# ScalarE normalises the tokens, the router's logits are formed without a transposed copy, and the start of the attention layer is reordered

## The diff under test

ScalarE normalises the tokens of all three layers with one activation, x times `rstd` plus `shift`, where VectorE forms `shift` = -mean times rstd. The logits are formed token by token, with the tile as the stationary operand and 32 columns (high and low router weights), and VectorE adds the two parts; the second product over `pick`, its load and the copies `lT` are gone. The logits of the first half and a row of `warm` matmuls come before the transposes of the second half (8 `warm` in the second feed-forward layer as before, 16 in the first, which had none there). The router's first two parts follow the second low part at once, and its exponential comes before the third Gelu. In attention the statistics of the first half are split over two late units of the feed-forward layer, the transposes and both `make_b` products come before the first projection, the 16 `warm` matmuls are gone, the keys and the rotary part of the second half move in part into the first steps of the loop, and ScalarE's exponential table is asked for ahead of the stretch. Other places of PSUM are used where this asks for it.

```diff
-        def tr_ps(t):
-            return ps[3][:, t % 2, 0:D]
-
-        LOGITS = ps[3][:, 0, 0:NT * E_RT]
-
-        first_pair_ps = [ps[3][:, 0, :], ps[3][:, 1, :], ps[0][:, 0, :],
-                         ps[1][:, 0, :], ps[1][:, 1, :], ps[2][:, 1, :]]
+        def tr_ps(t, l=None):
+            return ps[0 if l == 1 and t >= HT else 3][:, t % 2, 0:D]
+
+        LOGITS = ps[1][:, 0, 0:NT * 2 * E_RT]
+
+        first_pair_ps = [ps[3][:, 1, :], ps[3][:, 0, :], ps[2][:, 0, :],
+                         ps[3][:, 1, :], ps[3][:, 0, :], ps[2][:, 1, :]]
 
...
-                def logits_T(half):
-
-                    w = slice(half * HALF, (half + 1) * HALF)
-                    for c in range(NC):
-                        for n, v in enumerate((xT_hi, xT_lo)):
-                            ins = nc.tensor.matmul(ps[3][0:2 * E_RT, half, :],
-                                                   wr_st[:, c, :, :].rearrange("p a e -> p (a e)"), v[:, c, w],
-                                                   start=(c == n == 0), stop=(c == n == 1))
-                    ins.then_inc(s["lT_done"], 1)
+                def logits(half):
+
+                    for t in range(half * HT, (half + 1) * HT):
+                        for c in range(NC):
+                            for n, v in enumerate((xT_hi, xT_lo)):
+                                ins = nc.tensor.matmul(LOGITS[:, t * 2 * E_RT:(t + 1) * 2 * E_RT],
+                                                       v[:, c, t * P:(t + 1) * P],
+                                                       wr_st[:, c, :, :].rearrange("p a e -> p (a e)"),
+                                                       start=(c == n == 0), stop=(c == n == 1))
+                    ins.then_inc(s["logits_done"], 1)
 
 
...
                 pe.wait_ge(ln[2 * f]["xlo_ready"], HT)
                 shared_up(0)
                 shared_up(1)
+                pe.wait_ge(wr_split, 1)
                 if f == 1:
-
-                    warm(WARM // 2, ps[0][:, 0, 0:P])
+                    pe.wait_ge(x_attn, NT)
+                logits(0)
+                warm(WARM // 2 if f else WARM, ps[0][:, 0, 0:P])
                 norm_T(2 * f, HT, NT)
                 pe.wait_ge(ln[2 * f]["xlo_ready"], NT)
-                pe.wait_ge(wr_split, 1)
-                logits_T(0)
-                logits_T(1)
+                logits(1)
                 shared_up(2)
                 down(0, 0, FIRST[0][0])
-
-                pe.wait_ge(s["lT_ready"], 2)
-                for t in range(NT):
-                    ins = nc.tensor.matmul(LOGITS[:, t * E_RT:(t + 1) * E_RT], lT[0:2 * E_RT, t * P:(t + 1) * P],
-                                           pick[0:2 * E_RT, :], start=True, stop=True)
-                ins.then_inc(s["logits_done"], 1)
                 shared_up(3)
                 down(1, 1, FIRST[1][0])
                 for n in range(2):
...
                     pe.wait_ge(w_cut[f], 2 * E_SH + 2)
                     pe.wait_ge(s["gelu_done"], n + 3)
                     up(n, E_SH, n)
+                    if n == 0:
+                        pe.wait_ge(s["lm_ready"], 1)
                     down(n + 2, n, FIRST[n + 2][0])
 
...
                     if h % 8 == 7:
                         ins.then_inc(a_done, 1)
-                pe.wait_ge(fs[0]["x_done"], in_x(NU - 1))
+
                 def unit(u, par, out):
 
...
+                pe.wait_ge(fs[0]["x_done"], in_x(NU - 1))
                 make_b(0)
-                norm_T(1, 0, HT)
+                pe.wait_ge(fs[0]["x_done"], in_x(NU))
+                make_b(1)
                 pe.wait_ge(kvq_split, 1)
                 project(0)
-                pe.wait_ge(fs[0]["x_done"], in_x(NU))
-                make_b(1)
-                pe.wait_ge(alo_ready, 2)
-                warm(WARM, ps[2][:, 1, 0:P])
+                pe.wait_ge(kr_ready, 1)
                 norm_T(1, HT, NT)
 
-                pe.wait_ge(ln[1]["xlo_ready"], NT)
                 pe.wait_ge(staged, 1)
                 pe.wait_ge(cq_ready, 1)
-                unit(1, 0, first_pair_ps[1])
-                unit(0, 0, first_pair_ps[0])
-                pe.wait_ge(kr_ready, 1)
-                unit(2, 0, first_pair_ps[2])
+                for u in (1, 0, 2):
+                    unit(u, 0, first_pair_ps[u])
                 project(1)
                 pe.wait_ge(ql_done, 2)
                 pe.wait_ge(klo_ready, 1)
...
                 for u in (4, 5, 3):
                     unit(u, 0, first_pair_ps[u])
 
...
                 for u in (4, 5, 3):
                     unit(u, 0, first_pair_ps[u])
 
-                pe.wait_ge(kk_ready, 2)
                 for t in range(NT):
                     ins = nc.tensor.transpose(ps[2][:, 0, t * DL:(t + 1) * DL], kk[0:DL, t * P:(t + 1) * P],
                                               ident[0:DL, 0:DL])
                 ins.then_inc(v_done, 1)
-                pe.wait_ge(qn_done, 4)
-                pe.wait_ge(qc_done, 2)
                 scores(1, 0)
-                pe.wait_ge(v_ready, 1)
-                pe.wait_ge(klo_ready, 2)
 
                 def values_when_ready(p, s, first, more):
                     pe.wait_ge(clip_done, clipped(p, s))
                     if diagonal(s):
                         pe.wait_ge(mask_done, masked(p, s))
+                    if s == 0 and first:
+                        pe.wait_ge(v_ready, 1)
                     if s == 0 and not first:
                         pe.wait_ge(zT_ready, 2 * p - 1)
                     if s == KB and not first:
...
+            def normalise_tokens(l, half):
+
+                sc.wait_ge(ln[l]["shift_ready"], half + 1)
+                for t in range(half * HT, (half + 1) * HT):
+                    if t >= HT:
+                        sc.wait_ge(ln[l]["xT_done"], t - HT + 1)
+                    nc.scalar.activation(xn[:, t % HT, :], x[:, t, :], ACT.Identity, bias=shift[:, t:t + 1],
+                                         scale=rstd[:, t:t + 1]).then_inc(ln[l]["xn_ready"], 1)
...
                 high(1, 1)
+                normalise_tokens(2 * f, 1)
                 norm_hi(2 * f, 1)
-                for half in range(2):
-                    sc.wait_ge(s["lT_done"], half + 1)
-                    nc.scalar.copy(lT[0:2 * E_RT, half * HALF:(half + 1) * HALF], ps[3][0:2 * E_RT, half, :]
-                                   ).then_inc(s["lT_ready"], 1)
+                sc.wait_ge(s["lm_ready"], 1)
+                nc.scalar.activation(r_e[:], r_l[:], ACT.Exp).then_inc(s["e_ready"], 1)
                 for n in range(2 * E_SH):
 
                     sc.wait_ge(s["mlo_done"], n + 1)
                     gelu(n + 2, n)
                     high(n + 2, n)
-                    if n == 1:
-                        sc.wait_ge(s["lm_ready"], 1)
-                        nc.scalar.activation(r_e[:], r_l[:], ACT.Exp).then_inc(s["e_ready"], 1)
+
                 def routed(i, last):
...
-                for k in range(2):
+                def a_high(k):
...
+                nc.scalar.activation(table[:, 0:1], ident[:, 0:1], ACT.Exp).then_inc(table_used, 1)
+                normalise_tokens(1, 0)
+                a_high(0)
+                norm_hi(1, 0)
+                a_high(1)
                 take_b(0)
-                norm_hi(1, 0)
-                queries_high(0)
                 take_b(1)
                 sc.wait_ge(alo_ready, 2)
                 sc.wait_ge(qr_split, 3)
                 stage(0, 0)
                 stage(1, 1)
+                normalise_tokens(1, 1)
+                queries_high(0)
                 norm_hi(1, 1)
+                nope(0, 0, first_pair_ps[0])
                 keys_high(0)
-                nope(0, 0, first_pair_ps[0])
                 high(0, 0, 0)
                 high(1, 1, 0)
                 queries_high(1)
-                keys_high(1)
                 expo(0, 0)
                 nope(0, 1, first_pair_ps[3])
-                high(2, 2, 0)
                 sc.wait_ge(v_done, 1)
                 nc.scalar.copy(vv[:], ps[2][:, 0, :].rearrange("p (t w) -> p t w", w=DL)).then_inc(v_ready, 1)
-                high(3, 3, 0)
                 expo(1, 1)
 
                 def slot(p, par, s, more):
...
                         elif not first:
                             sc.wait_ge(add_done, added(p - 1, NS + before))
                         expo(NS * p + s + 2, (s + 2) % NS)
+                    if first and s == 0:
+                        high(2, 2, 0)
+                        high(3, 3, 0)
+                    if first and s == 1:
+                        keys_high(1)
                     if s == 2 and not first:
                         take(p - 1, 1)
                     if s == 10 and (type(p) is not int or p + 2 < NP):
...
                 for j in range(RING):
                     sc.wait_ge(w_loaded[1][j], 16)
                     nc.scalar.copy(w_hi[:, j, :], w_raw[:, j, :]).then_inc(w_high, 1)
+                normalise_tokens(2, 0)
                 norm_hi(2, 0)
 
 ```

(127 more changed lines are left out.)

4 lines of the change are left out of this document (1 added, 3 removed).

## What the kernel has to compute

```python
x = x + 0.5 * ffn(layernorm(x), Wsh_up, Wsh_down, Wrt_up, Wrt_down, W_router)
x = x + attn(layernorm(x), W_DQ, W_UQ, W_QR, W_DKV, W_UK, W_UV, W_KR, W_O)
x = x + 0.5 * ffn(layernorm(x), Wsh_up, Wsh_down, Wrt_up, Wrt_down, W_router)

def layernorm(x, eps=1e-5):
    return (x - mean(x)) / sqrt(var(x) + eps)

def ffn(x, ...):              # 2 shared experts, 16 routed ones, hidden width 128
    shared = sum_e gelu(x @ Wsh_up[e]) @ Wsh_down[e]
    probs = softmax(x @ W_router)                       # 16 experts
    gate = the two largest probs of each token, else 0
    routed = sum_e (gelu(x @ Wrt_up[e]) * gate[:, e]) @ Wrt_down[e]
    return shared + routed

def attn(x, ...):             # 16 heads, 128 wide plus a rotary part of 64; latent width 64
    q = concat((c_Q @ W_UQ.T), rope(c_Q @ W_QR.T))      # c_Q = x @ W_DQ.T
    k = concat((c_KV @ W_UK.T), rope(x @ W_KR.T))       # c_KV = x @ W_DKV.T
    weights = softmax(causal(clip(q @ k.T, -80, 80)) / sqrt(192))
    return (weights @ (c_KV @ W_UV.T)) @ W_O.T
```

## Baseline

| | before |
|---|---|
| median of 3 runs | 539.53 us (537.62 to 540.45) |
| time of the profiled execution | 541.6 us |
| its span | 539.8 us |
| mean granted clock of TensorE | 0.978 |
| TensorE busy | 503.8 us (93%) |
| VectorE busy | 458.1 us (85%) |
| ScalarE busy | 241.3 us (45%) |
| GpSimd busy | 91.9 us (17%) |
| chain that ended last | TensorE 62%, VectorE 27%, issue 7%, ScalarE 2% |

### Profiler output for the unedited kernel

The page is one execution under the profiler, slowest core; times in us unless marked ns, Lnnn a source line. Parts: engine busy times, 40 slices in busy tenths (PEclk is TensorE's granted clock), DMA queues, the critical chain, the costliest instruction groups (busy, mean ns, idle before and its releaser), DMA issues.

```text
span 539.8 us, 8951 instructions
## 1 busy us (share of the span) xinstructions
PE 503.8 (93%) x2860; PEld 384.0 (71%) x2860; DVE 458.1 (85%) x975; ACT 241.3 (45%) x379; POOL 91.9 (17%) x86
## 2 busy tenths in 40 slices
PE   5598999999788999999999999999899889999995
PEld 5288999998566666666666666665488679999995
DVE  6758898988857798999999999999845669899986
ACT  2353444443246555555555555554400454444441
POOL 4573344330011000000000000000000014434310
PEclk9698999999898999999999999999999999999999
DMA  7911121000000000000000000000211001111002
GB/s 245 417 70 39 41 58 41 18 1 1 1 2 0 2 0 2 1 1 0 0 0 0 0 0 0 0 1 1 80 39 40 1 1 60 39 58 39 0 1 80
DMA packets 9242, 18.58 MB, mean 34 GB/s; under 512 B 1280, under 2 KB 3328, under 8 KB 9088
## 3 DMA queue, kind: packets, MB, share of 16 engines
q1 hardware_dynamic: 8928, 18.22, 10.1%
q10 hardware_dynamic: 288, 0.02, 0.0%
HBM read 17.20 MB, written 1.05 MB: 34 GB/s over the span
## 4 chain that ended last, share of the span: by engine, by line
PE 62%; DVE 27%; issue 7%; ACT 2%; DVEq 1%; DMA 0%; POOL 0%; ACTq 0%
PE ps L232 15%; PE ps L233 14%; PE ps L234 14%; PE ps L647 5%; DVE psum_acc L1075 5%; PE ps L534 4%; DVE q_lo L1040 3%; DVE qu L1034 3%; PE ps L377 2%; DVE pr L1054 2%; DVE x L937 2%; PE ps L542 2%; PE ps L515 2%; DVE pr L1050 1%; DVE psum_acc L1072 1%
## 5 line engine op out<-in xcount | busy, mean ns | idle before, releaser
L767 ACT ACTIVATE pr<-ps 128x1024 f32<-128x1024 f32 (+1 forms) x96 | 77.3, 812 | 95.9 <-PE ps L234 95.7
L937 DVE SCALAR_TENSOR_TENSOR x<-ps,g_now,x 128x256 f32<-128x256 f32 x256 | 105.9, 475 | 16.7 <-PE ps L234 16.5
L316 POOL TENSOR_TENSOR w_hi<-w_raw,ones 128x512 fp32r<-128x512 f32 x32 | 33.8, 1056 | 366.2 <-PE ps L234 361.2
L232 PE MATMUL ps<-w_hi,m_hi 128*128 128x256 f32 x288 | 82.1, 285 | 6.4 <-DVE m_lo L943 6.4
L234 PE MATMUL ps<-w_hi,m_lo 128*128 128x256 f32 x288 | 82.0, 285 | 0.0
L233 PE MATMUL ps<-w_lo,m_hi 128*128 128x256 f32 x288 | 82.0, 285 | 0.0
L534 PE MATMUL ps<-pr,vv 128*64 128x512 f32 (+3 forms) x384 | 73.0, 500 | 1.0 <-DVE pr L1050 0.7
L232 PE MATMUL ps<-q_hi,kk_hi 128*128 128x512 f32 (+1 forms) x192 | 70.8, 369 | 3.2 <-ACT qu L756 2.5
L693 ACT CAST m_hi<-mm 128x512 fp32r<-128x512 f32 x72 | 44.8, 622 | 59.9 <-PE ps L234 59.7
L687 ACT ACTIVATE mm<-ps 128x512 f32<-128x512 f32 x72 | 43.1, 598 | 58.7 <-PE ps L234 55.6
L233 PE MATMUL ps<-q_lo,kk_hi 128*128 128x512 f32 (+1 forms) x192 | 66.6, 347 | 0.0
(11 more groups left out here) (114 smaller groups left out, 760.1 us busy)
## 6 DMA issues: line engine op xcount, KB each, us to landing
w_raw<-in_ffn SPq DMA_DIRECT2D x36, 256.0 KB, 2.7
wo<-in_wo SPq DMA_DIRECT2D x1, 2048.0 KB, 13.9
x<-in_x SPq DMA_DIRECT2D x8, 128.0 KB, 2.8
out<-x SPq DMA_DIRECT2D x8, 128.0 KB, 1.8
uq<-in_uq SPq DMA_DIRECT2D x1, 512.0 KB, 6.5
uk<-in_uk SPq DMA_DIRECT2D x1, 512.0 KB, 7.3
qr<-in_qr SPq DMA_DIRECT2D x1, 512.0 KB, 8.1
qs<-in_qs SPq DMA_DIRECT2D x1, 512.0 KB, 8.6
```

The costliest lines, as they stand in the source:

```text
L232: nc.tensor.matmul(o, ah, bh, start=start, stop=False, skip_group_check=True)
L316: nc.gpsimd.tensor_tensor(w_hi[:, slot, :], w_raw[:, slot, :], ones[:, 0:1].to_broadcast([P, EW]), ALU.mult).then_inc(w_cut[f], 1)
L767: nc.scalar.activation(pr[:, s % NPB, :, 0:w], ps[s % 2][:, :, 0:w], ACT.Exp, scale=SCALE).then_inc(exp_done, 1)
L937: nc.vector.scalar_tensor_tensor(out=x[:, t, :], in0=unit_out(m, b), scalar=0.5 if j is None else g_now[:, t, j:j + 1], in1=x[:, t, :], op ...
```

## Expected

The prediction took short serial stretches, where TensorE waits for VectorE and ScalarE or runs useless matmuls, as the bound. Gains of 5 + 2.5 + 7 = 14.5 us gave 525, stated as 526 us, 8 times in 10 between 520 and 533.

## Measured

The kernel now needs 1.5% less time.

The changed kernel takes 531.43 us, the median of 4 runs (531.21 to 531.66), where the kernel before, run beside it, took 539.99 us (537.62 to 542.13). The ratio is 0.9846 with a 95% interval of 0.982 to 0.9872: it is 1.5% faster, by about 8.3 us. The profiled execution took 531.66 us, its span 529.9 us (539.8 before, in an execution of 541.6 us, 1.6 us above its median; so the two spans lie 9.9 us apart, more than the two times).

What follows compares the result with a forecast made beforehand.

Steps and rivals of the forecast that it cites:

- the 7.5 for the feed-forward layers: Both feed-forward layers: the forecast's gains of 5 us in the first and 2.5 us in the second.
- Net 7 us in attention: Start of attention: second scores 8 to 10 us earlier, 2 us taken back for rotary work moved into the loop; net 7.
- The 3.77 us of warm matmuls leave the path: Attention: the useless matmuls, 3.77 us, leave the path, as does the table load of 1.28 us.
- 5 us in the first feed-forward layer: End of transposes to fourth unit's down product: 12 to 13 us instead of 18.4, after half a microsecond paid ahead.
- 2.5 us in the second feed-forward layer: Second feed-forward layer: loses the 1.88 us and half the waits, pays about 1.5 us for logits; gain 2.5 us.
- half of the waits: Second feed-forward layer's share of TensorE's waits for m_lo, 6.4 us in the two layers, most of which goes.
- the extra logits: Second feed-forward layer: about 1.5 us paid for logits ahead of the transposes.
- ScalarE's taking of the tokens is neutral at the start: Start: ScalarE normalising the tokens neither gains nor loses time.
- The rival named in the forecast: Exponential ahead of third Gelu, two 1.28 us table loads, stalls TensorE; deferred rotary work returns attention's gain: 542 us; slower 0.02.

## Afterwards

### Why the forecast held in the time and missed in its parts

The forecast was 526 us, with 520 to 533 as the range, and faster at 0.94. Measured were 531.43 us, faster by 1.5%, within the range and with about 60% of the forecast gain of 13.5 us. That it lay in the range was not the sum's doing: of its 14.5 us, the 7.5 for the feed-forward layers didn't come, and the range was wide enough for that.

**The main cause is the start of the attention layer.** With its changes alone the kernel has the ratio 0.9848, with the feed-forward changes alone 0.9999; all together have 0.9846. Between two executions with no stretch at the lower clock up to the second scores, one with the old and one with the new start of attention, the way from the first weight product to the first pair's sums fell from 54.7 to 46.0 us. Three parts of it were taken back one at a time. TensorE's waits ahead of and behind the second scores, with ScalarE's table load of 1.28 us, are the largest: 3.3 us in the traces (30.07 to 33.37 us from the first query product to the first sums), 4.4 us in the times (529.5 to 533.9 us), in a kernel whose deferral was undone. The 16 useless matmuls put back cost 2.8 us in the trace and 1.9 us in the times. The attention layer's tokens put back on VectorE cost 1.3 us in the trace and 1.4 us in the times (531.4 to 532.8 us). By the traces they add up to 7.4 of the 8.7 us; the rest, the new order of transposes and weight products and the earlier statistics among it, wasn't tried alone. By the times only the first of the three is clear of the scatter, and its 4.4 us count from a kernel that measured 1.9 us below the changed one, so they can't be added to the others.

**"Net 7 us in attention": about right, 8.2 us (1.52% of 539.4), on a wrong account.** The forecast booked the second scores 8 to 10 us earlier. They start 9.5 us earlier in the trace, but 2.0 of it were there already when the layer began and 1.6 are a stretch at the lower clock that only this execution of the kernel before had in its first projection (between executions with none up to there, 34.47 and 27.31 us from the first weight product to the second scores, it is 7.2 us). It then took 2 us back for the second half's rotary work, which moves into the first steps of the loop. That step failed: nothing was paid back. The stretch from the second scores to the first pair's sums is 1.6 us shorter, because the kernel before ran its first steps at half clock (3.3 us at a granted clock of 0.50 behind an idle stretch of 2.5 us). With the old waits and the late table that stretch of half clock is back. The deferral itself is worth 0.9 us in a trace and nothing in the time: undone it left 529.5 us. So my own theory after the result, that the deferral brought 3 to 5 us, was wrong too.

**"The 3.77 us of warm matmuls leave the path": true only in company.** Removed alone from the kernel before they gave 0.3% (ratio 0.997, 0.9936 to 1.0003). TensorE then waited 2.81 us for VectorE's low parts, 2.0 us more than with them, and ran the first query products at half clock. VectorE was not ready. Its statistics of the second half began 10.5 us after the weight products did, in the changed kernel 8.6 us; behind them it had four tiles to normalise, 1.4 us; and it began the first keys 15.9 us after the weight products began, in the changed kernel 13.0 us.

**"5 us in the first feed-forward layer": the step that failed.** From the logits behind the transposes to the fourth unit's down product, where the forecast expected 12 to 13 us for 18.4, it took 16.9, and of these 1.4 us nothing can be found in the time. Two terms were mis-sized. The first is the logits. The forecast set 3.62 us for the old products against about 1.5 for the new ones. But all eight old products ran at the lower clock (0.50), while the estimate was for the full one: the same eight take 1.87 us at full clock in the second layer, and the new ones 1.69 us. Behind the first layer's transposes the new ones took 3.15 us, as the clock fell there too. Only the second product, 1.90 us, really went.

The second and larger term is the router's 14 small operations, taken at 0.3 us each, 4.5 us. They took 9.2 us, from 27.30 to 36.51. GpSimd splits the attention layer's weights in just that stretch; some of its pieces and the VectorE operations beside them, from the changed kernel's timeline:

```profile
28.20 1.28 POOL L352 TENSOR_TENSOR qw<-qr,qw 128x512 fp32r<-128x512 f32 x1
31.42 1.11 POOL L354 CAST qw<-qs 128x1024 fp32r<-128x1024 f32 x1
32.61 2.42 POOL L356 TENSOR_TENSOR qw<-qs,qw 128x1024 fp32r<-128x1024 f32 x1
```

```profile
28.27 1.36 DVE L927 TENSOR_TENSOR r_l<-r_l,r_m 128x128 f32<-128x128 f32 x1
32.71 0.29 DVE L935 TENSOR_REDUCE r_m<-r_s 128x8 f32<-128x128 f32 x1
33.03 2.15 DVE L936 TENSOR_TENSOR r_s<-r_s,r_m 128x128 f32<-128x128 f32 x1
35.22 0.29 DVE L916 SCALAR_TENSOR_TENSOR r_a<-r_s,r_w 128x128 f32<-128x128 f32 x1
```

The operation of 2.15 us ends 0.15 us after GpSimd's at 35.03, and those behind it take 0.29 us. The one of 1.36 us ends 0.15 us after GpSimd's at 29.48. In the second layer, where GpSimd stands idle until 433.36, the same 14 take 4.5 us, 422.20 to 426.71, and none is over 0.3. In the kernel before, the router began at 32.70, at GpSimd's last piece, lost 1.5 us to it in an operation of 1.78 us, and met GpSimd twice more later (operations of 1.16 and 0.99 us). An earlier router thus ran into GpSimd. By the Trainium skill's page "SBUF — State Buffer" (section "SBUF: two separate sides") an operation of VectorE with two inputs in SBUF and one of GpSimd that reads SBUF take turns, each for its whole instruction. The trace agrees: the two-input operations stretch to between 0.6 and 2.15 us beside GpSimd, and the reduce with one input takes 0.29 us among them. Whether GpSimd's splits moved elsewhere give the time back wasn't tried.

**"2.5 us in the second feed-forward layer": nothing of it came.** The one pair of traces shows 1.3 us lost, but the layer took 118.65 to 120.21 us with the old code in three kernels and 118.42 to 120.34 us with the new one in seven, so neither a gain nor a loss is shown. The forecast named the terms, the product with `pick` and half of the waits against the extra logits, but held the clock at full. That is the part that failed. TensorE ran 1.21 of the 2.9 us of the transposes, then narrow logits, and the granted clock fell to 0.51 for 5.3 us: the 1.2 GHz level, at which the third unit's up product and the first down product took 5.3 us; the same row takes 2.8 us at the 2.4 GHz level in the first layer's later units. In the kernel before, the same gaps with wide logits behind them left it at 1.00, so the narrow logits have a part in it. With 7 more useless matmuls in each of the two gaps the clock stayed at 1.00 there, and the layer took 117.7 us. The first logit group was estimated at 1.5 us; 1.69 us was right at full clock, and 3.15 and 2.64 us were measured where it fell.

**"ScalarE's taking of the tokens is neutral at the start": right for both feed-forward layers.** With their tokens back on VectorE the kernel took 530.5 us, ratio 0.9837 (0.9806 to 0.9869). The four tiles in a row take 2.1 us on ScalarE and 1.4 us on VectorE, and the first layer's logits behind the transposes start at 24.12 and at 23.78 us: what ScalarE costs there is 0.3 us, too little for the time to show. In the attention layer the taking isn't neutral, as said above: it is worth 1.3 us there.

**The rival named in the forecast**, two table loads ahead of the third Gelu and a returned queue on VectorE, 542 us, didn't come: no wait of TensorE for ScalarE stands in the feed-forward layers, and the longest for `m_lo` is 1.0 us. By the Trainium skill's page "ScalarE: Activation LUTs" (section "What ACT_TABLE_LOAD costs") a load takes about 1283 ns; the load ahead of the exponential shows 1.28 us.

### What to carry to other kernels

In a serial prelude, look for waits that an instruction doesn't need (here scores that waited for the other half's queries) and for a table load behind them, before filler matmuls: here a filler that hid VectorE's lateness freed at most 0.6% by itself, and 2.8 us in the trace once VectorE was early. Small operations moved earlier have to be costed against what the other engines do at the new time, here GpSimd's splits, and not at their duration in a quiet stretch. A row that is read at the lower clock must not be set against an estimate at the full one. Matmuls made narrower can save less than their columns say when gaps lie beside them, since the products behind may run at the lower clock. And before a stretch is booked as won or lost from one trace of each kernel, look at the same stretch in every other trace with the same code.

### What the runs showed of the hardware that was not expected

VectorE's 128x128 two-input operations took 0.29 us alone and up to 2.15 us beside a GpSimd operation of 2.42 us. The granted clock fell to 0.51 with narrow logits behind two gaps of 0.8 and 0.9 us, and not at all with the gaps filled, the logits being the same, nor with the same gaps and wide logits. The same program's executions differ in their time with the mean granted clock: the kernel before without its useless matmuls ran from 533.59 us at 0.990 to 539.97 us at 0.978. And the same instructions meet the lower clock in one execution and not in the next: the 32 weight products of the new attention layer, with nothing changed ahead of them in the layer, took 3.67, 4.72 and 6.21 us in three traces.
